# Cross-attention divided after the weighted sums, and self-attention with a column of ones, in a one-core transformer block

### Which function is being tuned?

```python
def xattn(q, k, v, mask):                  # q: 16 x 64 x 512, k = v: 16 x 1601 x 512
    query, key, value = (split_heads(t @ w.T + b) for t, w, b in ...)
    scores = einsum('bhqd,bhkd->bhqk', query, key) / sqrt(32)
    attn = softmax(where(mask == 0, -1e9, scores))
    return merge_heads(einsum('bhqk,bhkd->bhqd', attn, value)) @ w_o.T + b_o

def attn(x):                               # 16 x 64 x 512, rows read as (h, t) by a reshape alone
    q, k, v = ((x @ w.T + b).reshape(16, 16, 64, 32) for w, b in ...)
    q, k = rope(q), rope(k)                # one angle for all rows
    p = softmax(einsum('bhqd,bhkd->bhqk', q, k) / sqrt(32))
    return merge_heads(einsum('bhqk,bhkd->bhqd', p, v)) @ wo.T + bo

def ffn(x):                                # weights ternary, activations rounded to 8 bits
    return bitlinear(silu(bitlinear(x, w_gate)) * bitlinear(x, w_up), w_down)

x = x + xattn(layernorm(x), ctx, ctx, mask)
x = x + attn(layernorm(x))
return x + ffn(layernorm(x))
```

### What does the change do?

In cross-attention the exponentials are no longer multiplied by the inverse of their sums. They are transposed and weighted as they are; ahead of the weighted sums TensorE spreads the four columns of `rsum` over a bank, by a product of each column, repeated 32 times, with the identity. VectorE inverts that bank, multiplies the weighted sums by it, and then adds the bias as before. In the second half-batch ScalarE's copy of the first transposed block stands ahead of the fourth exponential, where it stood behind it.

In self-attention the masked copies of the keys on GpSimd go: the scores are 64 by 64 products of 32 rows, for two steps at a time. The values get a 33rd column of ones, which leaves the sums of the exponentials beside the weighted sums, now products of 64 by 64 by 33; VectorE's own sums over the exponentials go. The outputs are taken at every step, in one product of 128 partitions, where they were taken at every fourth step in eight products of 64 partitions. The rounding of the third feed-forward weight moves on ScalarE behind the copies of the transposed outputs, and its clamping and conversion on VectorE between the first residual additions of the output projection.

```diff
@@ -397,7 +396,7 @@
 
             def turn(i):
 
-                pe.wait_ge(prob_ready, per_batch(b, 8, 4 * s + i + 1))
+                pe.wait_ge(exp_done, per_batch(b, 8, 4 * s + i + 1))
                 if i == 0:
                     pe.wait_ge(capped, per_batch(b, 8 * SB, 4 * SB * (s + 1) + 1))
...
@@ -413,16 +412,22 @@
                             if c == PARTS[part][-1]:
                                 mm.then_inc(turned, 1)
 
+            def spread_sums():
+                for e in ("act", "dve"):
+                    pe.wait_ge(laid[e], per_batch(b, 16, 8 * (s + 1)))
+                for i in range(4):
+                    mm = pe.matmul(PS[DK * i:DK * i + DK, SUM_BANK, 0:P], rsum[:, i:i + 1].to_broadcast([P, DK]),
+                                   ident[:, :], start=True, stop=True)
+                mm.then_inc(sums_spread, 1)
...
@@ -448,6 +453,7 @@
             if s == 0:
                 fill(10)
                 fill(11)
+            spread_sums()
             weigh(0)
             fill(12 - 2 * s)
             weigh(1)
...
@@ -526,9 +532,11 @@
             raise_exp(1)
             empty(4)
             raise_exp(2)
+            if s == 1:
+                lay("act", act, b, s, 0)
             raise_exp(3)
-            lay("act", act, b, s, 0)
             if s == 0:
+                lay("act", act, b, s, 0)
                 empty(6)
             lay("act", act, b, s, 1)
...
@@ -575,28 +583,27 @@
                                              nmax[:, i, n - 1:n] if n else BIG, ALU.add, ALU.min,
                                              nmax[:, i, n:n + 1]).then_inc(capped, 1)
 
-            def normalise(i):
-                dve.wait_ge(exp_done, per_batch(b, 8, 4 * s + i + 1))
-                dve.reciprocal(rinv[:, i:i + 1], rsum[:, i:i + 1]).then_inc(rinv_ready, 1)
-                dve.wait_ge(rinv_ready, per_batch(b, 8, 4 * s + i + 1))
-                dve.tensor_scalar(prob[i][:, 0:S2W], prob[i][:, 0:S2W], rinv[:, i:i + 1], None, ALU.mult).then_inc(prob_ready, 1)
+            def invert_sums():
+                dve.wait_ge(sums_spread, per_batch(b, 2, s + 1))
+                dve.reciprocal(inv_rep[:, :, :], PS[:, SUM_BANK, 0:P].rearrange("p (h n) -> p h n", h=HG)).then_inc(
+                    inv_ready, 1)
 
             def take_outputs_of():
                 dve.wait_ge(pv_done, per_batch(b, 2 * HG, HG * (s + 1) + 1))
+                dve.wait_ge(inv_ready, per_batch(b, 2, s + 1))
+                dve.tensor_tensor(out_now[:, :, :], PS[:, OB, 0:P].rearrange("p (h n) -> p h n", h=HG),
+                                  inv_rep[:, :, :], ALU.mult).then_inc(scaled, 1)
+                dve.wait_ge(scaled, per_batch(b, 2, s + 1))
                 for h in range(HG):
                     g = HG * s + h
-                    dve.tensor_scalar(featT[:, g, bass.ds(b * S, S)], PS[:, OB, S * h:S * h + S],
+                    dve.tensor_scalar(featT[:, g, bass.ds(b * S, S)], out_now[:, h, :],
                                       bv_col[:, g:g + 1], None, ALU.add).then_inc(o_taken, 1)
 
             for n in range(SB):
                 cap(n)
-            normalise(0)
-            normalise(1)
             if s == 0:
-                normalise(2)
                 empty(5)
                 lay("dve", dve, b, s, 0)
-                normalise(3)
...
                     split("dve", dve, b, 1)
+                invert_sums()
                 take_outputs_of()
                 empty(13)
             else:
...
                 empty(6)
-                normalise(2)
                 lay("dve", dve, b, s, 1)
-                normalise(3)
                 lay("dve", dve, b, s, 2)
...
+        OCT = H // 2
+        def place(st):
+            pair, j = divmod(st, 4)
+            u, octet = divmod(pair, 2)
+            return u, octet, j
 
...
-            for st in range(STEPS + 2):
-                if st < STEPS:
-                    u, hp = divmod(st, PAIRS)
-                    pe.wait_ge(kd_ready, st + 1)
-                    if st >= 2:
-                        pe.wait_ge(shifted2, st - 1)
-                    for hh in range(2):
+            def self_scores(m):
+                if m >= 2:
+                    pe.wait_ge(shifted2, 2 * m - 2)
+                u, octet, j0 = place(2 * m)
+                for hh in range(OCT):
+                    for j in (j0, j0 + 1):
                         for i in range(2):
-                            at = ((2 * u + i) * H + 2 * hp + hh) * 4
-                            mm = pe.matmul(PS[64 * i:64 * i + 64, 4 + st % 2, hh * 256:hh * 256 + 256],
-                                           q2[:, at:at + 4, :].rearrange("p r c -> p (r c)"),
-                                           kd[st % 2][:, i, hh, :, :].rearrange("p j k -> p (j k)"),
+                            at = ((2 * u + i) * H + OCT * octet + hh) * 4
+                            mm = pe.matmul(PS[S * i:S * i + S, j, hh * S:hh * S + S],
+                                           q2[DK * j:DK * j + DK, at:at + 4, :].rearrange("p r c -> p (r c)"),
+                                           k2[DK * j:DK * j + DK, at:at + 4, :].rearrange("p r c -> p (r c)"),
                                            start=True, stop=True)
-                    mm.then_inc(s2_done, 1)
-                if 1 <= st <= STEPS:
-                    t = st - 1
-                    pe.wait_ge(exp2_done, t + 1)
-                    if t >= 2:
-                        pe.wait_ge(pT2_ready, t - 1)
-                    src = p2[t % 2][:, :, :].rearrange("p a k -> p (a k)")
-                    for q in range(4):
-                        mm = pe.transpose(PS[:, 6 + t % 2, q * P:(q + 1) * P], src[:, q * P:(q + 1) * P], ident[:, :])
-                    mm.then_inc(turned2, 1)
+                mm.then_inc(s2_done, 1)
+            def self_turn(st):
+                pe.wait_ge(exp2_done, st + 1)
                 if st >= 2:
-                    t = st - 2
...
-                    mm.then_inc(pv2_done, 1)
+                    pe.wait_ge(pT2_ready, st - 1)
+                src = p2[st % 2][:, :, :].rearrange("p a k -> p (a k)")
+                for q in range(4):
+                    mm = pe.transpose(PS[:, 4 + st % 2, q * P:(q + 1) * P], src[:, q * P:(q + 1) * P], ident[:, :])
+                mm.then_inc(turned2, 1)
+            def self_weigh(st):
+                u, octet, j = place(st)
+                pe.wait_ge(pT2_ready, st + 1)
+                if st == 0:
+                    pe.wait_ge(v2_loaded, 32)
+                    pe.wait_ge(v2_ones, 1)
+                else:
+                    pe.wait_ge(o2_taken, st)
+                for q in range(4):
+                    for par in range(2):
+                        for i in range(2):
+                            keys = slice(S * par, S * par + S)
+                            mm = pe.matmul(PS[S * i:S * i + S, 6 + par, q * (DK + 1):(q + 1) * (DK + 1)],
+                                           pT2[st % 2][keys, q, S * i:S * i + S],
+                                           v2[keys, 4 * j + 2 * u + i, 4 * octet + q, :], start=True, stop=True)
+                mm.then_inc(pv2_done, 1)
+            self_scores(0)
+            self_scores(1)
+            for st in range(STEPS):
+                self_turn(st)
+                if st % 2 and st // 2 + 2 < STEPS // 2:
+                    self_scores(st // 2 + 2)
+                if st >= 1:
+                    self_weigh(st - 1)
+            self_weigh(STEPS - 1)
...
-                if ROUND_STEP <= st < ROUND_STEP + 4:
-                    round_weights(2, st - ROUND_STEP)
...
+                if (kind, t) == ("o", RT - 1):
+                    for q in range(4):
+                        round_weights(2, q)
...
-            pool.memset(v2[:, :, :, :, :, :].rearrange("p j b h q d -> p (j b h q d)"), 0.0).then_inc(v2_zero, 1)
+            pool.memset(v2[:, :, :, DK:DK + 1], 1.0).then_inc(v2_ones, 1)
...
-            total(0)
...
-                    total(2)
+            for i in range(3):
+                total(i)
...
-            def take_outputs(r):
...
-                    take_outputs((st - 5) // 4)
+            def take_output2(st):
+                u, octet, j = place(st)
+                dve.wait_ge(pv2_done, st + 1)
+                sums = PS[:, 6:8, 0:4 * (DK + 1)].rearrange("p a (q d) -> p a q d", d=DK + 1)
+                rl = rl2[:, st % 2, :].rearrange("p (a q) -> p a q", a=2)
+                dve.reciprocal(rl, sums[:, :, :, DK]).then_inc(rl2_ready, 1)
+                dve.wait_ge(rl2_ready, st + 1)
+                o = o_sb[:, 2 * j + u, OCT * DK * octet:OCT * DK * (octet + 1)].rearrange(
+                    "p (q a d) -> p a q d", a=2, d=DK)
+                dve.tensor_tensor(o, sums[:, :, :, 0:DK], rl.unsqueeze(3).to_broadcast([P, 2, 4, DK]),
+                                  ALU.mult).then_inc(o2_taken, 1)
+            for st in range(STEPS):
+                bank = PS[:, st % 4, :].rearrange("p (a k) -> p a k", k=S)
```

(108 more changed lines are left out.)

### What does the profiler show before the change?

The page is one execution under the profiler, slowest core; times in us unless marked ns, Lnnn a source line. Parts: engine busy times, 40 slices in busy tenths (PEclk is TensorE's granted clock), DMA queues, the critical chain, the costliest instruction groups (busy, mean ns, idle before and its releaser), DMA issues.

```text
span 1999.4 us, 44673 instructions
## 1 busy us (share of the span) xinstructions
PE 1886.7 (94%) x19842; PEld 1367.1 (68%) x19842; DVE 1043.4 (52%) x2465; ACT 744.5 (37%) x1123; POOL 60.8 (3%) x98
## 2 busy tenths in 40 slices
PE   6999999999999999999999999999999979986888
PEld 5577777777777777777777777777777754554444
DVE  4254545454545454545454545454636355266876
ACT  3143434343434342424242424242424232454233
POOL 0000000000000000000000000000000005032000
PEclk9999999999999999999999999999999979988999
DMA  5020202020101010101010101010101032720000
GB/s 187 0 67 1 67 2 67 2 67 8 61 22 47 22 47 22 46 23 46 22 46 23 46 22 46 22 46 22 47 22 46 2 144 111 163 87 1 0 16 27
DMA packets 58001, 88.46 MB, mean 44 GB/s; under 512 B 19024, under 2 KB 35408, under 8 KB 56400
## 3 DMA queue, kind: packets, MB, share of 16 engines
q1 hardware_dynamic: 57808, 85.59, 13.5%
HBM read 81.39 MB, written 4.19 MB: 43 GB/s over the span
## 4 chain that ended last, share of the span: by engine, by line
PE 85%; ACT 8%; DVE 5%; issue 2%; DMA 0%; POOL 0%; ACTq 0%; DVEq 0%; POOLq 0%
PE PS L340 21%; PE PS L341 18%; PE PS L342 17%; PE PS L764 6%; PE PS L394 5%; PE PS L411 5%; ACT prob L516 5%; PE PS L430 5%; PE PS L794 2%; PE PS L884 1%; PE PS L1421 1%; ACT kT L474 1%; ACT probT L459 1%; DVE o_sb L1100 1%; PE PS L811 1%
## 5 line engine op out<-in xcount | busy, mean ns | idle before, releaser
L340 PE MATMUL PS<-c_hi,wk_hi 128*128 128x512 f32 (+2 forms) x1024 | 375.8, 367 | 16.7 <-DVE c_lo L496 12.3
L341 PE MATMUL PS<-c_lo,wk_hi 128*128 128x512 f32 (+2 forms) x1024 | 355.7, 347 | 0.0
L342 PE MATMUL PS<-c_hi,wk_lo 128*128 128x512 f32 (+2 forms) x1024 | 352.5, 344 | 0.0
L340 PE MATMUL PS<-wv_hi,c_hi 128*128 128x512 f32 (+1 forms) x832 | 344.1, 414 | 0.6 <-DVE kT L476 0.6
L341 PE MATMUL PS<-wv_lo,c_hi 128*128 128x512 f32 (+1 forms) x832 | 333.8, 401 | 0.0
L342 PE MATMUL PS<-wv_hi,c_lo 128*128 128x512 f32 (+1 forms) x832 | 329.7, 396 | 0.0
L474 ACT ACTIVATE kT<-PS,bk_col 128x512 f32<-128x512 f32 (+2 forms) x176 | 111.4, 633 | 523.7 <-PE PS L342 523.7
L574 DVE CUSTOM_DVE_ANT_0 prob<-PS,nmask,nmax 128x402 f32<-128x402 f32 x384 | 221.2, 632 | 154.2 <-issue 154.2
L340 PEld LDWEIGHTS PS<-c_hi,wk_hi 128*128 128x128 f32 x1024 | 193.3, 189 | 120.7 <-issue 60.6
L516 ACT ACTIVATE prob<-prob,nmax 128x1608 f32<-128x1608 f32 x128 | 208.0, 1630 | 16.1 <-DVE nmax L574 16.1
L342 PEld LDWEIGHTS PS<-c_hi,wk_lo 128*128 128x128 f32 x1024 | 193.6, 189 | 22.9
(11 more groups left out here) (160 smaller groups left out, 1798.9 us busy)
## 6 DMA issues: line engine op xcount, KB each, us to landing
c_raw<-in_ctx SPq DMA_DIRECT2D x32, 1024.0 KB, 5.4
c_raw<-in_ctx SPq DMA_DIRECT2D x16, 644.0 KB, 4.7
c_raw<-in_ctx SPq DMA_DIRECT2D x16, 512.0 KB, 4.2
raw<-in_w_gate SPq DMA_DIRECT2D x1, 4096.0 KB, 13.8
raw<-in_w_up SPq DMA_DIRECT2D x1, 4096.0 KB, 17.3
raw<-in_w_down SPq DMA_DIRECT2D x1, 4096.0 KB, 12.6
x_n<-in_x SPq DMA_DIRECT2D x1, 2048.0 KB, 16.7
x_res<-in_x SPq DMA_DIRECT2D x1, 2048.0 KB, 8.5
```

Of the source, the lines that this page charges most:

```text
L340: pe.matmul(psum, lh, rh, start=(i == 0), stop=False)
L341: pe.matmul(psum, lh, rl, start=False, stop=False)
L342: last = pe.matmul(psum, ll, rh, start=False, stop=(i == n - 1))
```

### How long did it take before?

| | |
|---|---|
| time, median of 3 runs (lowest to highest) | 1997.33 us (1991.29 to 2000.38) |
| the profiled execution's own time / its span | 2001.29 us / 1999.4 us |
| granted TensorE clock, mean | 0.976 of full speed |
| TensorE products, busy | 1886.7 us (94%) |
| VectorE, busy | 1043.4 us (52%) |
| ScalarE, busy | 744.5 us (37%) |
| GpSimd, busy | 60.8 us (3%) |
| chain that ended last, by engine | TensorE 85%, ScalarE 8%, VectorE 5% |

### What was expected?

TensorE was taken to bound the batch loop, and self-attention to lie wholly on the path, with VectorE's work afterwards 2.1 us a step. Terms -22 - 1 + 6 - 25 + 2 = -40 us: 1997 to 1958 us, range 1943 to 1977 us.

### Did it help?

The kernel now needs 1.6% less time.

The kernel after takes 1966.76 us (median; 1963.72 to 1967.19) beside 1998.86 us before (four runs, among them the three of the table above), a ratio of 0.9841 with a 95% interval of 0.981 to 0.9872: 32 us faster, inside the range that was forecast (1943 to 1977 us) and 9 us above its centre. The profiled execution has a span of 1964.9 us at a mean granted clock of 0.973.

What follows compares the result with a forecast made beforehand.

Steps and rivals of the forecast that it cites:

- Self-attention, forecast -25 us: Self-attention stage: VectorE needs about 2.1 us a step after the change, so the stage falls from 75 to 50 us.
- its margin of 16 us: Self-attention: allowance within the 50 us estimate for semaphores, absolute sums on ScalarE and the pipeline's fill and drain.
- The early copy, forecast -22 us: Second half-batches: copying before ScalarE's fourth exponential removes nearly all of TensorE's 1.7 us wait per round, saving 22 us.
- The division, forecast +6 us in the loop: Cross-attention: four 128-column products added on TensorE in each of 32 half-batches cost 0.15 to 0.3 us each time, 6 us.
- its strongest risk: Half-batches: TensorE stalls 2 us more in each while self-attention gives nothing, about 2045 us; slower given 0.02.
- The last half-batch, forecast -1 us: Last half-batch, nothing left to fill: taking the division by the sums off VectorE gives about 1 us.
- the clamping between the additions, forecast +2 us: Output projection: clamping the third weight between the residual additions costs 2 us of a VectorE chain.

### Why was the prediction right in its sum, and where its terms were wrong?

The kernel became 32 us faster (1998.86 to 1966.76 us). The main cause is the new self-attention: its stage fell from 74.6 to 50.1 us, and alone it made the kernel 19.8 us faster (1980.92 beside 2000.73 us). The loop over the batches gave 12.5 us in the traces, as a gain of 28.7 us in the second half-batches less a loss of 16.2 us in the first ones, and the stages behind self-attention took 6.2 us back. The forecast sum was -40 us, and the two traces differ by -34.4 us: the loop fell short by 3.5 us (-12.5 for -16) and the stages behind self-attention by 4.2 us (+6.2 for +2), while 2.9 us ahead of the loop went without any edit there.

- **Self-attention, forecast -25 us, measured -24.4 us: right in size, wrong in its reason.** The forecast took VectorE's operations, 2.1 us a step, as what sets the time, with 50 us for the stage. In the trace after, TensorE sets it: scores, transposes and weighted sums take 3.02 us a step back to back, at a granted clock of 0.51. Taking VectorE's maximum twice, 11 us of added work, cost the stage 2.3 us. With two wide products added in each step the granted clock rose to 0.91 and the stage fell to 40.6 us. The forecast never asked at which clock the new, small products would run; its margin of 16 us over VectorE's 34 us was meant for semaphores, ScalarE and the pipeline, and that it met 50.1 us was luck. Nor was it tested which part of the edit freed the time: in the old stage's chain GpSimd's copies, which the forecast set in front of each step, hold 3.7 us and the products that take the outputs 12.3 us.
- **The early copy, forecast -22 us: the wait went, but not by the copy alone.** The forecast took the wait of 1.7 us in front of the second transposes as ScalarE's alone. With the copy alone moved, 1.1 us of it stayed, now for VectorE's copies of the same block, which stood behind the multiplications by the inverse sums. That kernel was 19.5 us faster all the same: its loop gained 8.8 us by the shorter wait and 7.7 us because TensorE no longer fell to its lower clock behind it, as it had in five of 15 rounds of the kernel before. The profile names only the releaser that came last; the other ended 0.6 us ahead of it.
- **The division, forecast +6 us in the loop, alone +13.5 us there and +15.5 us in all: the step that failed.** The spreading on TensorE was sized rightly: 0.24 us in each half-batch, 7.4 us in 31. The forecast set nothing for the path behind the weighted sums, though it named that stall as its strongest risk. The inversion, 0.95 us, stands in VectorE's list behind a split that waits for ScalarE, so the outputs came 0.3 to 1.6 us too late for the next scores, 11.8 us in 13 rounds. With the inversion one place earlier, into VectorE's idle time, this wait went and the kernel took 1956.22 us, 10.5 us less.
- **What the two did together.** Without the multiplications VectorE's copies are early too, so the division takes away nearly all of the 17.7 us of wait that the early copy leaves. That is the main reason why the parts alone, -19.5, +15.5 and -19.8 us, add up to -23.8 us and the whole change made -32 us. The whole gains 8 us over that sum and not 17.7 us, in part because the trace of the division alone had three stretches at the lower clock fewer than the kernel before (about 4.6 us), a gain that the early copy has as well. Beside the early copy alone the division still did not pay as it was placed: the loop takes 1512.5 us with the early copy alone, 1516.8 us with both, and 1504.1 us with both and the inversion earlier.
- **The last half-batch, forecast -1 us, measured -0.9 us**, and the clamping between the additions, forecast +2 us, is 2.4 us of VectorE's chain (1.14 and 1.23 us, seen there in the trace). All stages behind self-attention together grew by 6.2 us; of the other 3.8 us no cause was tested, and kernels with the same code there differ by up to 3 us.

The Trainium skill's page "TensorE: Matmul & The Clock Gate", in the section "What's actually happening", says that TensorE's clock has two states, 1.2 and 2.4 GHz, that the throttled one is the default and that activity releases it. The trace agrees that there are two levels, but a high busy share did not bring the upper one: in self-attention TensorE was busy for 47.2 of 50 us and was granted 0.51 of full speed.

### What carries over to other kernels?

When work is moved off a loaded engine, look at what stands in front of its replacement in the other engine's list and not only at how long the replacement takes: an operation of 0.95 us that was ready 4 us early cost 10 us by its place behind a wait. A wait in front of an engine has to be followed to every engine that it waits for, since the next one may have ended only half a microsecond ahead of the one named. Where a stage is rebuilt from small products, read the granted clock of that stage before trusting durations taken at another clock.

### What did the runs show of the hardware?

- Self-attention from products of 32 rows by 64 columns and of 64 rows by 33 columns ran at a granted clock of 0.50 to 0.51 from end to end, in all four traces that had it without the added wide products, though TensorE was busy for over 90% of the stage. The old stage, with scores from 128 rows, had 0.82 in the kernel before. With two bf16 products of 128 x 128 by 512 columns ahead of each step's transposes it had 0.91, and the same transposes took 294 ns where they had taken 435 ns. Which of the stage's products holds the clock down was not tested (the 64 transposes stand in the old stage too), nor what in the added products raises it, their width, their 128 rows or their type.
- In the loop, stretches at the lower clock behind a wait in front of the second transposes were seen only in the traces in which TensorE waited 1.7 us there in each round: five, two and five stretches of 3.4 us, each begun 1.0 to 1.8 us behind the end of such a wait. In the five traces in which that wait was 1.1 us or gone there were none; the kernel after has one other, at the start of its loop (94.0 to 97.5 us).
- VectorE's reciprocal of 128 x 128 elements out of PSUM took 0.95 us where a product of the same shape out of PSUM took 0.29 us. The Trainium skill's page "VectorE: DVE Perf Modes", in the section "First, the fixed hardware budget", says that the reciprocal is an iterative divide with a repeat count of 8. An estimate by that page, 8 cycles for each of the 128 elements at the 0.96 GHz that it gives, is 1.07 us; the measured 0.95 us is 11% less. Beside a reciprocal of 8 elements a partition, 0.21 us in self-attention, the measured cost is 6.2 ns an element ((950 - 208) / 120).
